# The last one-hot feature is gathered in the first macro, tables are staged in seven places, and pair packing moves behind a group of one-hot rows

**Trace summary.** One profiled execution on the slowest core, in us unless ns is written; L12 is line 12 of the kernel. 1 busy time (PEld: TensorE's weight loads), 2 busy tenths in 40 slices (PEclk: granted clock), 3 DMA queues, 4 the chain that ended last, 5 costly groups with the idle time before them and its releaser, 6 DMA issues.

```text
span 380.5 us, 13757 instructions
## 1 busy us (share of the span) xinstructions
PE 346.1 (91%) x6222; PEld 315.3 (83%) x6222; DVE 259.2 (68%) x334; ACT 159.3 (42%) x302; POOL 252.6 (66%) x266
## 2 busy tenths in 40 slices
PE   0585699999999999999999999999999999999996
PEld 0574598998899898998899898997999898997785
DVE  3794688889638991879729892779828993673231
ACT  3655644362345333362354425353353525331311
POOL 3888877777777777777777774777657775772000
PEclk9999699999999999999999999999999999999999
DMA  8999844334233442344223431343314331120000
GB/s 184 256 246 231 220 106 102 111 80 113 64 82 87 108 99 51 94 103 107 74 63 103 106 93 43 81 107 94 88 39 112 103 93 54 54 58 23 3 3 2
DMA packets 18494, 36.52 MB, mean 96 GB/s; under 512 B 5676, under 2 KB 7477, under 8 KB 18436
## 3 DMA queue, kind: packets, MB, share of 16 engines
q1 hardware_dynamic: 9844, 18.59, 19.6%
q0 software_dynamic: 8192, 16.79, 17.8%
q10 hardware_dynamic: 400, 0.26, 0.3%
HBM read 35.61 MB, written 0.01 MB: 94 GB/s over the span
## 4 chain that ended last, share of the span: by engine, by line
PE 82%; DVE 7%; DMA 7%; ACT 2%; issue 2%; SPq 1%; ACTq 0%
PE look L302 22%; PE look L304 19%; PE prod L319 13%; PE mlp L332 11%; PE look L282 7%; PE mlp L338 7%; DMA byj<-in_tbl 5%; DVE hot L600 3%; DMA emb<-in_tbl 2%; PE mlp L327 2%; DVE feats L646 1%; DVE table_lo L587 1%; ACT table_hi L463 1%; PE look L332 1%; PE look L338 1%
## 5 line engine op out<-in xcount | busy, mean ns | idle before, releaser
L260 POOL DMA_INDIRECT rows<-in_tbl,index x256 | 251.6, 983 | 92.0 <-issue 76.0
L600 DVE TENSOR_SCALAR hot<-shifted 125x1056 fp32r<-125x1056 f32 (+3 forms) x200 | 207.3, 1074 | 76.6 <-PE look L304 70.3
L302 PE MATMUL look<-hot,table_hi 125*128 125x256 f32 x720 | 182.4, 293 | 22.8 <-DVE table_lo L587 17.2
L304 PE MATMUL look<-hot,table_lo 125*128 125x256 f32 x720 | 174.1, 282 | 0.0
L302 PEld LDWEIGHTS look<-hot,table_hi 125*128 125x128 f32 x720 | 137.6, 191 | 28.7 <-issue 12.9
L304 PEld LDWEIGHTS look<-hot,table_lo 125*128 125x128 f32 x720 | 137.8, 191 | 0.2
L484 ACT ACTIVATE shifted<-id_rows,shifts 125x512 f32<-125x512 int32 (+1 forms) x96 | 61.0, 685 | 69.1 <-DVE hot L600 67.2
L493 ACT COPY emb<-look 128x256 f32<-128x256 f32 (+1 forms) x96 | 35.3, 457 | 67.2 <-PE look L304 48.8
L319 PEld LDWEIGHTS prod<-emb 128*26 128x26 f32 x4096 | 43.4, 103 | 12.8 <-issue 1.7
L319 PE MATMUL prod<-emb 128*26 128x26 f32 x4096 | 53.2, 191 | 0.8 <-issue 0.3
L332 PE MATMUL mlp<-feats_t,w_sb 128*128 128x256 f32 (+3 forms) x192 | 42.8, 373 | 1.4 <-DVE feats_t L608 0.7
(11 more groups left out here) (44 smaller groups left out, 69.2 us busy)
## 6 DMA issues: line engine op xcount, KB each, us to landing
id_rows<-in_ids_t SPq DMA_DIRECT2D x40, 256.0 KB
rows<-in_tbl,index POOLq DMA_INDIRECT x256
emb<-in_tbl SPq DMA_DIRECT2D x8, 448.0 KB
id_rows<-in_ids_t SPq DMA_DIRECT2D x8, 128.0 KB
byj<-in_tbl SPq DMA_DIRECT2D x2, 448.0 KB
byj<-in_tbl SPq DMA_DIRECT2D x1, 560.0 KB
w_sb<-in_w SPq DMA_DIRECT2D x2, 256.0 KB
w_sb<-in_w SPq DMA_DIRECT2D x1, 512.0 KB
```

The costliest lines, as they stand in the source:

```text
L260: nc.gpsimd.indirect_dma_start(out=rows[r][:, i * DIM:(i + 1) * DIM], out_offset=None, in_=tables[f], in_offset=bass.IndirectOffsetOnAxis( ...
L302: nc.tensor.matmul(half, table_hi[k + i][0:ROWS_P, c, :], seen, start=(c == 0 and i == 0), stop=False, skip_group_check=True)
L304: last = nc.tensor.matmul(half, table_lo[k + i][0:ROWS_P, c, :], seen, start=False, stop=(c == CHUNKS[k] - 1), skip_group_check=True)
L600: nc.vector.tensor_scalar(hot[x % HOTS][0:ROWS_P, 0:pieces * PIECE].rearrange("p (a b) -> p a b", b=PIECE), shifted[use % 2][0:ROWS_P, 0:p ...
```

**Old kernel.**

| what | value |
|---|---|
| time, median of 3 | 384.14 us (383.85 to 384.33) |
| the profiled execution | 382.3 us, span 380.5 us |
| TensorE busy, whole span | 346.1 us (91%) |
| TensorE busy, 0 to 10 / 10 to 20 / 20 to 30 / 30 to 40 / 40 to 50 us | 0.00 / 6.13 / 7.48 / 5.54 / 7.50 us |
| granted TensorE clock in these stretches | 1.00 / 1.00 / 1.00 / 1.00 / 0.66 |
| DMA share in these stretches | 0.82 / 1.04 / 1.05 / 1.04 / 0.72 |
| TensorE busy, 100 to 300 us | 49.1 to 49.2 us of every 50, clock 1.00 |
| VectorE and ScalarE busy, whole span | 259.2 us (68%), 159.3 us (42%) |
| VectorE packs the pairs of one macro (L646), at 170.49 us | 0.96 us |
| one group of one-hot rows by VectorE, four units, at 158.04 us | 4.96 us |

**Reference program.**

```
e = stack([tbl_f[ids[:, f]] for f in range(27)], axis=1)      # (2048, 27, 128)
z = einsum("bnd,bmd->bnm", e, e)[lower triangle, j > i]        # (2048, 351)
h = concat([z, dense_ctx], axis=1)                             # (2048, 367)
h = maximum(h @ W_top1 + b_top1, 0)                            # 367 x 512
h = maximum(h @ W_top2 + b_top2, 0)                            # 512 x 256
y = h @ W_top3                                                 # 256 x 1
```

**Modification.** In the first macro (tiles 0 and 1), feature 10 is gathered by indirect DMA as a fifth row group of one row, so its one-hot look-up in macro 0 is gone. All five groups of two are looked up ahead of the first macro. Tables come in at seven places (the parts of `emb[2]`, `byj`, `h1`, `w1_sb`, `w2_sb`) in place of four. The ids of groups 0 and 1 of macro 1 go ahead of table 10, and table 10 is split late in macro 0. The weights are loaded after the last table is split, since two places are the weights' own tiles. On VectorE, `pack_pairs` of the macro before comes behind the one-hot rows of group 0 of the next macro, not ahead of them.

```diff
+def row_groups(t):
+    ng = FEATURES - N_ONE_HOT
+    return [(f, GROUP) for f in range(0, ng, GROUP)] + [(ng + N_EARLY, N_ONE_HOT - N_EARLY)] * (t < 2)
...
-    STAGE = [k % 4 for k in range(NO - 1)] + [3]
+        PLACE = [0, 1, 2, 3, 4, 5, 6, 0, 4, 6, 5]
...
 (SyncE)
             def load_table(k):
-                if STAGE_USE[k] > 0:
-                    before = max(x for x in range(k) if STAGE[x] == STAGE[k])
-                    sp.wait_ge(lo_made, before + 1)
+                if PLACE[k] in PLACE[:k]:
+                    sp.wait_ge(lo_made, PLACE.index(PLACE[k]) + 1)
...
-            load_ids(0, 0)
-            load_table(0)
-            load_table(1)
-            load_ids(0, 1)
-            load_table(2)
-            load_table(3)
-            for k in range(4, NO):
-                if k in (4, 6, 8, 9):
-                    load_ids(0, {4: 2, 6: 3, 8: 4, 9: 5}[k])
+            for g in range(EARLY):
+                load_ids(0, g)
+                load_table(2 * g)
+                load_table(2 * g + 1)
+            load_ids(1, 0)
+            load_ids(1, 1)
+            for k in range(N_EARLY, NO):
                 load_table(k)
-            load_ids(1, 0)
+            load_ids(1, 2)
+            load_ids(1, 3)
+            load_ids(1, 4)
+            load_ids(1, 5)
+            sp.wait_ge(lo_made, NO)
             load_weights()
-            for m in range(1, MACROS):
+            for m in range(2, MACROS):
+                load_ids(m, 0)
                 for g in range(1, NGR):
                     load_ids(m, g)
...
 (TensorE)
             def macro(m):
                 turn_rows(2 * m)
-                look_up(m, 4)
-                look_up(m, 5)
+                if m > 0:
+                    look_up(m, 4)
+                    look_up(m, 5)
...
-            for g in range(4):
+            for g in range(EARLY):
                 look_up(0, g)
...
 (ScalarE, macro)
                 copy_turned(2 * m, 0, 3)
-                shift_ids(m + 1, 0)
-                copy_turned(2 * m, 3, TG)
-                copy_looked_up(m, 4)
-                shift_ids(m + 1, 1)
-                copy_looked_up(m, 5)
+                if m > 0:
+                    shift_ids(m + 1, 0)
+                copy_turned(2 * m, 3)
+                if m > 0:
+                    copy_looked_up(m, 4)
+                    shift_ids(m + 1, 1)
+                    copy_looked_up(m, 5)
...
+                if m == 0:
+                    for k in range(N_EARLY, NO):
+                        round_table(k)
...
 (ScalarE, ahead of the first macro)
-            for g in range(4):
-                shift_ids(0, g + 2)
-                round_table(2 * g + 4)
-                if 2 * g + 5 < NO:
-                    round_table(2 * g + 5)
-                copy_looked_up(0, g)
+            shift_ids(0, 2)
+            round_table(4)
+            round_table(5)
+            copy_looked_up(0, 0)
+            shift_ids(0, 3)
+            round_table(6)
+            round_table(7)
+            copy_looked_up(0, 1)
+            shift_ids(0, 4)
+            round_table(8)
+            round_table(9)
+            copy_looked_up(0, 2)
+            shift_ids(1, 0)
+            copy_looked_up(0, 3)
+            shift_ids(1, 1)
+            copy_looked_up(0, 4)
...
 (VectorE)
             def macro(m):
-                make_hot(m, 4, 3)
-                make_hot(m, 5)
+                if m > 0:
+                    make_hot(m, 4, 3)
+                    make_hot(m, 5)
+                if m < LAST:
+                    make_hot(m + 1, 0)
+                if m > 1:
+                    copy_y(m - 2)
                 if m > 0:
                     pack_pairs(m - 1, 0, 2)
                 if m == LAST:
-                    copy_y(m - 2)
                     return
-                make_hot(m + 1, 0, 0, 2)
-                if m > 1:
-                    copy_y(m - 2)
-                make_hot(m + 1, 0, 2)
                 make_hot(m + 1, 1)
...
                 make_hot(m + 1, 3, 3)
+                if m == 0:
+                    for k in range(N_EARLY, NO):
+                        make_rest(k)
                 make_hot(m + 1, 4, 0, 3)
```

More of the change, by code:

```diff
@@ L11 @@
 N_ONE_HOT = 11
+N_EARLY = 10
 GROUP = 4
@@ L51, in build @@
     NG, NO = len(gathered), len(one_hot)
+    order = gathered + one_hot
     MACROS = ids_t.shape[0]
@@ L69, in build @@
     TG = NG // GROUP
-    RING = 2 * TG - 1
+    RING = 7
     SLOTS = 3
@@ L79, in build @@
     UNITS = [CHUNKS[k] // 2 for k, n in GROUPS]
-    FIRST_UNIT = [sum(UNITS[:g]) for g in range(NGR + 1)]
-    UPM = FIRST_UNIT[-1]
     PIECES = [2 * n * MACRO // PIECE for k, n in GROUPS]
@@ L84, in build @@
     assert all(tables[f].shape[0] == ROWS_P * c for f, c in zip(one_hot, CHUNKS)) and N2 == 2
-    STAGE = [k % 4 for k in range(NO - 1)] + [3]
-    STAGE_USE = [STAGE[:k].count(STAGE[k]) for k in range(NO)]
-    bank_uses = [("look", 0, g) for g in range(4)]
+    EARLY = N_EARLY // 2
+    looks = [(m, g) for m in range(MACROS) for g in range(EARLY if m == 0 else NGR)]
+    look_no = {x: i for i, x in enumerate(looks)}
+    first_unit, units = {}, 0
+    for m, g in looks:
+        first_unit[m, g] = units
+        units += UNITS[g]
+    turns = [(t, g) for t in range(TILES) for g in range(len(row_groups(t)))]
+    turn_no = {x: i for i, x in enumerate(turns)}
+    index_at, rows_due, columns, counts = [], [], 0, [0] * RING
+    for i, (t, g) in enumerate(turns):
+        index_at.append(columns)
+        columns += row_groups(t)[g][1]
+        counts[i % RING] += 16 * row_groups(t)[g][1]
+        rows_due.append(counts[i % RING])
+    bank_uses = [("look", 0, g) for g in range(EARLY)]
     for m in range(MACROS):
[L93 to L96, removed]
+        for h in range(2):
+            bank_uses += [("turn", 2 * m + h, g) for g in range(len(row_groups(2 * m + h)))]
+            after = [(m, 4)] * (m > 0) + [(m, 5), (m + 1, 0), (m + 1, 1)] if h == 0 else [(m + 1, 2), (m + 1, 3)]
+            bank_uses += [("look", *x) for x in after if x in look_no]
     use_of = {u: i for i, u in enumerate(bank_uses)}
@@ L110, in build @@
         table_lo = [sb(f"table_lo{k}", [P, CHUNKS[k], DIM], f32r) for k in range(NO)]
-        index = sb("index", [P, TILES * NG], i32)
+        index = sb("index", [P, columns], i32)
         rows = [sb(f"rows{r}", [P, GROUP * DIM]) for r in range(RING)]
@@ L128, in build @@
         y_row = sb("y_row", [1, MACRO])
[L131 to L137, removed]
+        places = [emb[2][:, :, :, :].rearrange("p q s f -> p (q s f)")[:, i * 1024:(i + 1) * 1024] for i in range(3)]
+        places += [byj[:, :, :, :].rearrange("p h j i -> p (h j i)"), h1[:, :, :].rearrange("p n b -> p (n b)"),
+                   w1_sb[:, :, :].rearrange("p c n -> p (c n)"), w2_sb[:, :, :].rearrange("p c n -> p (c n)")]
+        PLACE = [0, 1, 2, 3, 4, 5, 6, 0, 4, 6, 5]
+        coming = [places[PLACE[k]][0:ROWS_P, 0:CHUNKS[k] * DIM].rearrange("p (c d) -> p c d", c=CHUNKS[k])
+                  for k in range(NO)]
         look = [ctx.enter_context(nc.psum_tensor(f"look{i}", [P, BANK], f32)) for i in range(BANKS)]
@@ L148, in build @@
         weights_in = sem("weights_in")
-        stage_in = [sem(f"stage_in{s}") for s in range(4)]
+        table_in = [sem(f"table_in{k}") for k in range(NO)]
         hi_made = sem("hi_made")
@@ L178, in load_table @@
             def load_table(k):
-                if STAGE_USE[k] > 0:
-                    before = max(x for x in range(k) if STAGE[x] == STAGE[k])
-                    sp.wait_ge(lo_made, before + 1)
+                if PLACE[k] in PLACE[:k]:
+                    sp.wait_ge(lo_made, PLACE.index(PLACE[k]) + 1)
                 rows_of = tables[one_hot[k]].rearrange("(p c) d -> p c d", c=CHUNKS[k])
                 for lo, hi in ((0, 112), (112, ROWS_P)):
-                    sp.dma_start(stage(k)[lo:hi, :, :], rows_of[lo:hi, :, :]).then_inc(stage_in[STAGE[k]], 16)
+                    sp.dma_start(coming[k][lo:hi, :, :], rows_of[lo:hi, :, :]).then_inc(table_in[k], 16)
             def load_ids(m, g):
                 k, n = GROUPS[g]
-                use = m * NGR + g
+                use = look_no[m, g]
                 if use >= 2:
@@ L230, in _ @@
                     store_y(m - 3)
-                if m < LAST:
-                    load_ids(m + 1, 0)
             store_y(LAST - 2)
@@ L250, in _ @@
             pool.wait_ge(index_in, 16)
[L251 to L263, removed]
+            for use, (t, g) in enumerate(turns):
+                r = use % RING
+                if use >= RING:
+                    pool.wait_ge(turned_rows, use - RING + 1)
+                first, n = row_groups(t)[g]
+                for i in range(n):
+                    at = index_at[use] + i
+                    nc.gpsimd.indirect_dma_start(
+                        out=rows[r][:, i * DIM:(i + 1) * DIM], out_offset=None, in_=tables[order[first + i]],
```

(57 more changed lines are left out.)

**Estimate beforehand.** The prediction took TensorE to bound the kernel from 60 us on, so the start and its few waits count. Gains of 6.5 and 3 us less 1 us lost gave 8.5 us, 384.1 to 375.6 us, range 371.5 to 380.

**Effect.** The kernel needs nearly the same time, 0.43% more.

The changed kernel took 385.71 us (median of 20 runs, 382.37 to 388.17) against 383.88 us (median of 20) for the kernel before: a ratio of 1.0043, 95% interval 1.0022 to 1.0063. It is slower by 0.4%. The forecast was 375.6 us, with 371.5 to 380 as the range.

The account below looks back on a forecast made before the run.

Parts of the forecast that it names:

- the earlier start: Start, before macro 1: without waiting for table 10, its first look-up begins near 44 us, 7.9 us earlier; 6.5 us taken.
- the sum: Whole kernel: 6.5 us from the start plus 3 from packing minus 1 for weights, 8.5 us off 384.1 us.
- The strongest rival, the late weights: Late macro 0: weights ahead of macro 2's ids hold up ScalarE and banks 5 us or more; 386 us, slower 0.04.
- case for slower: Whole kernel: late weights delaying ids, lower clock at the start, delayed packing holding up feature transposes; 386 us, chance 0.04.
- The packing of pairs: Behind group 0, six macros: first one-hot row 0.9 us earlier, against 5.0 us of waits; part returns, 3 us taken.

**Why the prediction was wrong.**

**The main cause: the start was shortened past the gathers.** In the changed kernel TensorE reached the first tile of macro 1 at 70.81 us, 6.3 us earlier than the 77.07 us of the kernel before. But the last rows of that tile landed only at 80.32 us. GpSimd, which gathers the rows, issues one gather per 1.25 us (up to 2.0 us apart while the DMA engines are full), one after the other from 7.48 us on. It has to issue 50 of them up to there, two more than before, since macro 0 gathers one feature more for each of its two tiles. So the last one started at 77.14 us; the 50th of the kernel before, whose TensorE was 6.3 us later, started at 76.75 us. TensorE waited 7.3 us and then ran on a lower granted clock (0.76 and 0.73 in the two stretches from 70 to 90 us). With nine of these gathers left out the changed kernel took 377.4 us in place of 385.7 us; the kernel before, with the same nine left out, took 384.1 us, against 383.9 us with them. And with the weights and ids out of the gathers' way, two gathers fewer took the changed kernel from 384.7 to 381.8 us.

**Where the 3.6 us between the two profiled spans come from.** In macro 1 the transposes of its first tile ended at 81.54 us against 79.04 us: 2.5 us later. The last row group's transposes began 1.9 us later (80.45 us against about 78.6 us) and took 0.6 us more on the lower clock (1.09 us against about 0.5 us for four). The 1.9 us are made of a last gather that started 2.9 us later (2.5 us for two gathers, the rest from the start and from one slow gather), took 0.6 us longer to land beside the weights, and had had 1.7 us to spare (0.1 us of issue is left); the two profiles give these terms, and no run parts them further. The look-ups after them, up to the point where the chain passes to the one-hot rows, took 5.64 us (81.54 to 87.18 us) against 3.78 us (79.04 to 82.82 us), 1.9 us more, on the lower clock. From there to the first look-up of macro 2 it was 2.65 us against 3.53 us, 0.9 us less by the new packing order, and 0.2 us were lost behind it. So the first ReLU in macro 1 is 3.7 us late (105.04 against 101.35 us). From there to the first ReLU in macro 6 the changed kernel needed 213.95 us against 215.80 us, 1.85 us less. From that one to the first ReLU in macro 7 it needed 34.72 us against 33.12 us, 1.6 us more, 1.4 us of it in one wait. 3.7 - 1.85 + 1.6 is 3.45 us, of the 3.6 us.

**The step that failed.** The prediction carried the earlier start, worth 6.5 us, to the end of the kernel as if only TensorE, ScalarE, VectorE and the tables could hold macro 1. The start itself was sized well: the first look-up of macro 1 began at 44.95 us, forecast 44 us, and before at 51.55 us (the prediction read 51.9 us), 6.6 us earlier, where 6.5 us were taken. But the sum had no line for GpSimd, and so put the rows' lateness at nothing. It was in the profile before: GpSimd's gathers stood in rows of 1.25 us, its idle time up to 110 us was put down to "issue" (22.6 us) and to a wait for TensorE only once (0.3 us), and the last gather of that tile started at 74.24 us when TensorE wanted its rows from 77.07 us on. With 2.6 us to land it is there at 76.8 us (an estimate from that landing time), while the last row group of the tile is transposed from about 78.6 us on: some 1.7 us of slack. Of the 6.5 us no more than that could arrive, and the two extra gathers, at 1.25 us each, used up more than all of it: 1.7 - 2.5 is 0.8 us lost in place of 6.5 us gained, before the longer landing and the lower clock came on top.

**The strongest rival, the late weights.** The change loads the 1.3 MB of weights late in macro 0 (issued from 67.32 us on), ahead of the ids of macro 2. The prediction gave them 1 us and put them, with ids queued behind them, into its case for slower. They are a second limit at almost the same time, and what they hold up is not only the ids: they hold up the landing of the rows, which the prediction did not say. Taking two gathers away beside them gave nothing (385.6 us), and the last gather then took 6.11 us to land in place of 2.6 us. Taking the weights and ids out of the way alone gave nothing either (384.7 us, 0.6% above the kernel before on the same chip). Two gathers less on top of that gave 2.9 us (381.8 us). So removing either one leaves the other, which lets the last row land at 79 to 81 us all the same; the gathers are the limit that stays when nothing else is in the way. With nine gathers less and the ids ahead of the weights the kernel took 376.4 us, 2.0% under the kernel before. That is near the forecast of 375.6 us: the forecast was that of a kernel in which no rows and no ids come late.

The Trainium skill, page "DMA: Bandwidth & Descriptors", section "Issuing engines are not separate DMA queues", says that transfers issued by different engines end up on the same 16 DMA engines and interleave there. This case agrees: a gather issued by GpSimd landed after 2.59 us with no weights under way, and after 6.11 us beside weights that SyncE had issued. The same page, section "Anatomy of one DMA — SWDGE (gpsimd) path", gives about 2.0 us fixed and a small part by size for one such transfer, which agrees roughly with the 2.59 us. It calls the generation of descriptors small. Here a row of gathers is bound by the 1.25 us that each takes on GpSimd (0.94 us busy and 0.30 us to the next); whether the 0.94 us are the generation of descriptors, no run here shows.

**The packing of pairs.** The prediction took 3 us for it, out of 5.0 us of waits. The waits did fall to 0.3 us, and the macros in the middle became 0.4 us shorter each (42.79 against 43.16 us); with the 0.9 us of the first one that is 2.7 us, close to the 3 us. What was overlooked is the last macro, where no one-hot rows follow: there the new order only puts VectorE's copy of y, which waits 1.56 us for a matmul that follows both look-ups, in front of the packing. TensorE waits 1.4 us for it. With the old order put back in that macro alone the wait is gone and that stretch is 1.45 us shorter in the trace (the kernel took 383.5 us, which does not stand clear of the changed kernel). Net of this the new order is worth about 1.3 us.

**What stays open.** The tables' places, the ids' order and the extra gather were changed together, and only the two gathers' own cost was measured (2.9 us with the weights away). Whether the packing order alone would make the kernel before faster was not tried; the traces put it at about 1.3 us. One gather that started between 65 and 69 us took 2.03 to 2.13 us on GpSimd in place of 0.94 us in six of the eight kernels with the new start, also in one with the weights last, and 1.22 and 1.50 us in the two others; in the kernel before none there did. This cost of up to 1.2 us is in the numbers, and its cause is not known. The start itself moves by some 3 us from one profiled execution to the next: TensorE reached tile 2 between 70.4 and 73.7 us in the eight kernels with the new start, at 77.07 us in the kernel before and at 80.03 us in it with nine gathers left out. So the 6.3 us and the 1.7 us of slack are those of one pair of executions.

**What to carry to other kernels.**

Before a gain in one stage is carried to the end, ask of every producer that runs at a fixed pace from the start (here the gathers, 1.25 us each) when its nth item is due and when it is there. The time between the two is all that an earlier consumer can win, and once it is used up an item added to such a producer costs its full pace. A transfer that is moved to a later place moves into somebody else's time; here 1.3 MB of weights landed just when the last gather and the next ids were due. And where an order of work is changed in a loop, read the first and the last round by themselves: in them the wait that the new order hides may not exist.

**What the runs showed of the hardware.**

A gather of 128 rows of 512 bytes costs GpSimd 1.25 us in a row of them, and up to 2.3 us while the DMA share is 1.04 (kernel before, 30 to 40 us, the gather at 33.20 us). The last gather of tile 2 landed after 2.6 us in three kernels with no weights under way, and after 3.18, 5.65 and 6.11 us in three whose 1.3 MB of weights had been issued from 67.3, 70.2 and 69.8 us on. In macro 1 of the changed kernel TensorE had stood still for 5.7 and 1.1 us, with four transposes between; the matmuls of the look-up that followed came at first every 0.21 us and then every 0.12 us, the two levels of the clock (1.2 and 2.4 GHz), with 0.76 and 0.73 granted over the two stretches.
